# A graph network on one core: hand-offs of the attention walk moved by a slot, lane numbers read from PSUM, four scatter tables

### What does this kernel compute?

```python
def _L0(x, src, dst, w):                       # "weighted"
    return segment_sum(x[src] * w[:, None], dst, N)

def _L1(x, src, dst, W1, b1, W2, b2):          # two hops, 16 wide
    norm = dinv[src] * dinv[dst]
    z = segment_sum((x @ W1)[src] * norm[:, None], dst, N) + b1
    return segment_sum((z @ W2)[src] * norm[:, None], dst, N) + b2

def _L2(atom, bond, W, attn_l, attn_r, gamma, beta, src, dst):   # attention, 2 heads
    h_edge = ((atom[src] + bond) @ W).reshape(-1, H, D)
    el = einsum("ehd,hd->eh", h_edge, attn_l)
    er = einsum("nhd,hd->nh", (atom @ W).reshape(-1, H, D), attn_r)
    s = leaky_relu(el + er[dst], 0.2)
    ex = exp(s - segment_max(s, dst, N)[dst])
    alpha = ex / segment_sum(ex, dst, N)[dst]
    h = segment_sum(h_edge * alpha[..., None], dst, N).mean(axis=1)
    return relu(batch_norm(h) * gamma + beta)

def _L3(x, w, beta, eps, row=src, col=dst):    # sums by SOURCE, unsorted
    ea = w / sqrt(segment_sum(w * w, row, N))[row]
    a = softmax_by(row, beta * ea)             # self loops with weight 1
    return (1 + eps) * xn + segment_sum(a[:, None] * xn[col], row, N)

x = layernorm(x + _L0(...)); x = layernorm(x + _L1(...))
x = layernorm(x + _L2(...)); x = layernorm(x + _L3(...))
```

### Which lines change?

Five parts, in one diff.

- Attention walk: the score one-hots are made one group ahead; the score add and the four sums of a group are done by VectorE one slot later; gathered rows are freed by the three row operations of a group (`edge_sums`), not by the score add; the index fill waits for the gathers; heading runs 11 slots behind instead of 8, and the softmax steps are spread over slots 0 to 10 instead of 0 to 6. The small softmax results move from `pb` to `hist` in PSUM.
- The lane numbers (and, in the weighted sum, two vectors) are copied to PSUM before the walks, and VectorE's comparisons read them there.
- Four scatter tables instead of eight; the rest of the scatter walk is unchanged in text, with `TABLES` in its waits.
- `finish` reads the parts (now 8) from two queues into three buffers.

```diff
-TABLES = 8
+TABLES = 4
-LAG = 8
+LAG = 11
...
+        lanes_near = pb[:, 0:P]
+        v_near = pb[:, P:P + 2 * F]
...
# sum_by_lane, VectorE
-                            lanes_free[:, :].unsqueeze(1).to_broadcast([P, GROUP, P]),
+                            lanes_near.unsqueeze(1).to_broadcast([P, GROUP, P]),
...
-                                    v_rows[:, 0:2, :].unsqueeze(1).to_broadcast([P, GROUP, 2, F]),
+                                    v_near.rearrange("p (h f) -> p h f", h=2).unsqueeze(1)
+                                    .to_broadcast([P, GROUP, 2, F]),
...
-                                        hi[:, j, :], lanes_free[:, 0:NB], scratch[:, bass.ds(at + (S + j), 1)],
+                                        hi[:, j, :], lanes_near[:, 0:NB], scratch[:, bass.ds(at + (S + j), 1)],
...
# attention walk, GpSimd
-                gathers(block, walk_no, d.nodes2, XW, s.scored, 0)
+                gathers(block, walk_no, d.nodes2, XW, s.edge_sums, 0, 3)
...
# attention walk, VectorE
+                    def score_onehots(g):
+                        half, place = g // 2 % 2, g % 2
+                        if place == 0:
+                            dve.wait_ge(s.lane_loaded[half], lanes_due)
...
+                        nc.vector.tensor_scalar(
+                            onehot2[:, place * GROUP:(place + 1) * GROUP, :].rearrange("p s e -> p (s e)"),
+                            bcast2[:, half, place * GROUP * P:(place + 1) * GROUP * P], lane_id[:, 0:1], None,
+                            ALU.is_equal).then_inc(s.lane_onehots, 1)
...
                     def slot(chunk, g, scoring, softening, heading):
                         hc, hg = headed(chunk, g)
+                        if (scoring or last) and not first:
+                            dve.wait_ge(s.er_ready, er_due)
+                            dve.reg_add(er_due, er_due, 1)
+                            place = slice((g - 1) % NG * GROUP, (g - 1) % NG * GROUP + GROUP)
+                            to = raw[:, (chunk.number if g else chunk.number - 1) % 2, :, place]
+                            dve.wait_ge(s.edge_sums, chunk(3 * NG, 3 * g + 12))
+                            nc.vector.tensor_tensor(
+                                to, to, pa[:, (g + 1) % 2 * 512:(g + 1) % 2 * 512 + 2 * GROUP]
+                                .rearrange("p (s h) -> p h s", h=2),
+                                ALU.add).then_inc(s.scored, 1)
                         if scoring:
-                            dve.wait_ge(s.er_ready, chunk(NG, g + 1))
-                            nc.vector.tensor_scalar(
-                                onehot2[:, place * GROUP:(place + 1) * GROUP, :].rearrange("p s e -> p (s e)"),
...
+                            score_onehots(g + 1)
...
                         if heading:
                             dve.wait_ge(s.head_matmuls, matmuls_due)
                             dve.reg_add(matmuls_due, matmuls_due, GROUP)
                             head_onehots(hc(CS, (hg + 1) * GROUP), (hg + 1) % 2)
+                            if not (chunk.i is None and chunk.number == 1 and g == LAG):
+                                sums_in(*((hc, hg - 1) if hg else (hc.before(1), NG - 1)))
+                            if hg == 0:
+                                rescale(hc)
...
-                            dve.wait_ge(s.edge_sums, chunk(3 * NG, 3 * (g + 1)))
-                            dve.wait_ge(s.er_ready, chunk(NG, g + 3))
-                            nc.vector.tensor_tensor(
-                                to, to, pa[:, g % 2 * 512:g % 2 * 512 + 2 * GROUP].rearrange("p (s h) -> p h s", h=2),
-                                ALU.add).then_inc(s.scored, GROUP)
-                        if heading:
-                            dve.wait_ge(s.head_matmuls, matmuls_due)
-                            for j in range(GROUP):
-                                nc.vector.tensor_tensor(to, to, sums[:, (hg * GROUP + j) % SUMS, 0:2 * FX],
-                                                        ALU.add).then_inc(s.head_adds, 1)
                         if softening and g == 0:
                             boundaries(chunk.before(1))
+                        if softening and g == 1:
                             within_rows(chunk.before(1))
-                        if softening and g == 2:
+                        if softening and g == 4:
                             across_rows(chunk.before(1))
-                        if softening and g == 3:
+                        if softening and g == 6:
                             less_maxima(chunk.before(1))
...
# attention walk, ScalarE
-                            act.wait_ge(s.scored, chunk(CS, RING + g * GROUP))
+                            for q in range(RING // GROUP):
+                                act.wait_ge(s.gathered[q], gathers_due)
+                            act.reg_add(gathers_due, gathers_due, 16 * GROUP)
                             fill_idx(act, src_col, span(chunk(CS, g * GROUP + RING), RING), (g // 4 + 1) % 2)
...
# finish
+            def bring_in(engine, of_engine):
+                for m, (t, h) in enumerate(parts):
+                    if m % 2 != of_engine:
+                        continue
+                    if m >= 3:
+                        engine.wait_ge(s.finish_used, m - 2)
+                    of = d.scattered[t][h * half_blocks * P:(h + 1) * half_blocks * P, :]
+                    to = scratch[:, (m % 3) * words:(m % 3 + 1) * words]
+                    engine.dma_start(to.rearrange("p (b f) -> p b f", f=FX),
+                                     of.rearrange("(b p) f -> p b f", p=P)).then_inc(s.finish_in[m % 3], 16)
```

More of the change, by code:

```diff
@@ L259, in build @@
         s.finish_used = sem("finish_used")
-        s.finish_in = [sem(f"finish_in{h}") for h in range(2)]
+        s.finish_in = [sem(f"finish_in{h}") for h in range(3)]
         s.proj_out = sem("proj_out")
@@ L520, in walk, with vectors_to_psum, _, lanes_to_psum @@
             n.batch += 3 * len(batches)
+        def vectors_to_psum():
+            with nc.Block() as block:
+                @block.scalar
+                def _(act):
+                    nc.scalar.copy(v_near, v_rows[:, 0:2, :].rearrange("p h f -> p (h f)")).then_inc(s.act, 1)
+                    n.act += 1
+                    act.wait_ge(s.act, n.act)
+        def lanes_to_psum():
+            with nc.Block() as block:
+                @block.scalar
+                def _(act):
+                    nc.scalar.copy(lanes_near, lanes_free[:, :]).then_inc(s.act, 1)
+                    n.act += 1
+                    act.wait_ge(s.act, n.act)
         CH = max(c for c in range(1, 8) if NB % (2 * c) == 0)
@@ L634, in span, with block_numbers @@
             return slice(at, at + length) if isinstance(at, int) else bass.ds(at, length)
-        def block_numbers(engine, at):
+        def block_numbers(engine, at, length=RING):
             return nc.values_load_multi_w_load_instructions(
-                walk_sb[0:1, span(at, RING)], engines=[engine], min_val=0, max_val=NB - 1,
+                walk_sb[0:1, span(at, length)], engines=[engine], min_val=0, max_val=NB - 1,
                 skip_runtime_bounds_check_because="steps less tiles, which lies within the blocks")[1]
@@ L646, in tile_numbers, with gathers @@
                 skip_runtime_bounds_check_because="a count of tiles, which lies within them")[1]
-        def gathers(block, walk_no, table, width, freed, freed_base):
+        def gathers(block, walk_no, table, width, freed, freed_base, per_group=GROUP):
             @block.gpsimd
@@ L654, in _ @@
                 pool.reg_mov(filled, 2 * walk_no * ITS + 1)
-                pool.reg_mov(free, freed_base + GROUP)
+                pool.reg_mov(free, freed_base + per_group)
                 with pool.Fori(0, ITS) as _i:
@@ L662, in _ @@
                             pool.wait_ge(freed, free)
-                            pool.reg_add(free, free, GROUP)
+                            pool.reg_add(free, free, per_group)
                         pool.indirect_dma_start(
@@ L974, in within_rows @@
                         dve.wait_ge(s.soft_pe, chunk(4, 9))
-                        nc.vector.tensor_scalar(fwd, pb[:, 0:P], 0.2, None, ALU.mult).then_inc(s.soft_dve, 1)
+                        nc.vector.tensor_scalar(fwd, hist[:, 0:P], 0.2, None, ALU.mult).then_inc(s.soft_dve, 1)
                         dve.wait_ge(s.soft_dve, chunk(soft_steps, soft_steps + 5))
-                        nc.vector.tensor_tensor(score, pb[:, 0:P], fwd, ALU.max).then_inc(s.soft_dve, 1)
+                        nc.vector.tensor_tensor(score, hist[:, 0:P], fwd, ALU.max).then_inc(s.soft_dve, 1)
                         dve.wait_ge(s.soft_dve, chunk(soft_steps, soft_steps + 6))
@@ L1039, in _ @@
                     blocks = [None]
-                    lanes_due, rows_due, bonds_due, matmuls_due, adds_due = (
```

(85 more changed lines are left out.)

53 lines of the change are left out of this document (24 added, 29 removed).

### Where does the old version spend its time?

One profiled execution on the slowest core, in us unless ns is written; L12 is line 12 of the kernel. 1 busy time (PEld: TensorE's weight loads), 2 busy tenths in 40 slices (PEclk: granted clock), 3 DMA queues, 4 the chain that ended last, 5 costly groups with the idle time before them and its releaser, 6 DMA issues. The chain is left out here.

```text
span 25880.0 us, 312150 instructions
## 1 busy us (share of the span) xinstructions
PE 12890.0 (50%) x55406; PEld 11991.7 (46%) x55407; DVE 11198.2 (43%) x36562; ACT 3866.6 (15%) x15454; POOL 18537.3 (72%) x16795
## 2 busy tenths in 40 slices
PE   2333333677777733333335555555554444444442
PEld 2333333566666633333335555555544444444442
DVE  4555555555555555555554444444451111111112
ACT  1222222000000000000002333333321111111111
POOL 6777777677777777777756555555538888888885
PEclk6555555555555555555555555555555555555555
DMA  3222222100000022222223333333325555555555
GB/s 54 51 51 51 51 51 51 43 6 6 6 6 6 6 56 58 58 58 58 58 53 84 81 81 81 80 80 81 81 53 89 86 88 87 87 87 87 87 87 96
DMA packets 2305328, 1567.97 MB, mean 61 GB/s; under 512 B 1827144, under 2 KB 1975368, under 8 KB 2304808
## 3 DMA queue, kind: packets, MB, share of 16 engines
q1 hardware_dynamic: 1366506, 1162.56, 15.8%
q0 software_dynamic: 908352, 397.61, 15.1%
q10 hardware_dynamic: 29952, 3.42, 0.1%
HBM read 1409.83 MB, written 152.12 MB: 60 GB/s over the span
## 5 line engine op out<-in xcount | busy, mean ns | idle before, releaser
L664 POOL DMA_INDIRECT rows<-hop,idx x6656 | 6602.7, 992 | 2092.9 <-issue 2092.0
L1283 POOL DMA_INDIRECT scattered<-rows,idx x3328 | 5259.1, 1580 | 1046.5 <-issue 888.1
L813 PE MATMUL sums<-rows,onehot 128*128 128x16 f32 x13312 | 3134.2, 376 | 3966.3 <-DMA rows<-hop,idx 3833.3
L664 POOL DMA_INDIRECT rows<-nodes,idx x3328 | 3237.3, 973 | 2439.6 <-DVE bcast L1096 1496.3
L813 PEld LDWEIGHTS sums<-rows,onehot 128*128 128x128 f32 x13312 | 2963.6, 328 | 4252.2 <-DVE acc L776 2530.2
L664 POOL DMA_INDIRECT rows<-in_x,idx x3328 | 3328.6, 1000 | 1064.8 <-issue 994.1
L776 DVE TENSOR_TENSOR acc<-acc,sums 128x16 f32 (+1 forms) x9984 | 1884.6, 189 | 4846.8 <-PE sums L813 3543.4
L1322 PE MATMUL pa<-side,onehot 128*128 128x65 f32 x6656 | 1630.5, 424 | 3194.9 <-ACT side L1368 3193.5
L1322 PEld LDWEIGHTS pa<-side,onehot 128*128 128x128 f32 x6656 | 1486.8, 328 | 3329.3 <-ACT side L1368 1792.0
L813 PE MATMUL sums<-side,onehot 128*128 128x65 f32 x6656 | 1614.5, 421 | 2751.8 <-ACT side L693 2572.3
L1306 DVE TENSOR_TENSOR onehot<-bcast,src_col 128x512 f32<-128x512 f32 x832 | 576.3, 693 | 5183.7 <-PE pa L1322 5183.7
(11 more groups left out here) (250 smaller groups left out, 13108.5 us busy)
## 6 DMA issues: line engine op xcount, KB each, us to landing
bcast<-src_rows SPq DMA_DIRECT2D x832, 512.0 KB, 4.6
bcast<-lane SPq DMA_DIRECT2D x832, 512.0 KB
onehot<-in_edge_attr SPq DMA_DIRECT2D x3328, 32.0 KB
rows<-hop,idx POOLq DMA_INDIRECT x6656
scratch<-in_edge_attr SPq DMA_DIRECT2D x3328, 32.0 KB
rows<-in_x,idx POOLq DMA_INDIRECT x3328
rows<-nodes,idx POOLq DMA_INDIRECT x3328
scattered<-rows,idx POOLq DMA_INDIRECT x3328, 3.2
```

The lines of the kernel that those rows point to most:

```text
L664: pool.indirect_dma_start(out=rows[:, k % RING, 0:width], out_offset=None, in_=table, in_offset=bass.IndirectOffsetOnAxis(ap=idx[:, k:k + ...
L813: nc.tensor.matmul(sums[:, j % SUMS, 0:width], onehot[:, j % (2 * GROUP), :], of, start=True, stop=True).then_inc(s.matmuls, 1)
L1283: pool.indirect_dma_start(out=d.scattered[t], out_offset=bass.IndirectOffsetOnAxis(ap=idx[:, k:k + 1], axis=0), in_=rows[:, k % RING, 0:FX ...
```

### How fast was the old version?

| what | value |
|---|---|
| median of the timed runs | 25,870.35 us |
| profiled execution, its own time | 25,881.81 us |
| span of that execution | 25,880.0 us |
| TensorE busy (matmul) / VectorE / ScalarE / GpSimd | 12,890 / 11,198 / 3,867 / 18,537 us |
| granted TensorE clock, mean | 0.506 of full speed |
| attention walk, from 14,000 to 18,000 us: GpSimd / TensorE / VectorE busy | 2,298 / 2,386 / 1,896 us |
| scatter, from 21,000 to 24,000 us: GpSimd busy | 2,516 us |
| reading the tables back | from 25,674 to 25,795 us |

### Did it help?

New time over old: 0.9284, so faster.

The kernel after takes 24,016.6 us, the median of four runs (24,015.15 to 24,020.32), beside 25,868.41 us for the kernel before (four runs): a ratio of 0.9284, interval 0.9268 to 0.9300, 1852 us less. The forecast was 24,390 us, with a range from 23,950 to 24,800.

A forecast was written before the change was run, and what follows sets the result against it. The prediction took GpSimd's gathers, 5.1 us a slot, to bound the attention walk once VectorE and TensorE overlap. Its terms, 1260 + 150 + 66 = about 1480 us less, gave 24,390 us, range 23,950 to 24,800.

The forecast's parts named there:

- The hand-offs let the engines overlap: Attention walk: one-hots a slot ahead and adds a slot late overlap VectorE and TensorE; 1260 us less over 832 slots.
- GpSimd's 5.1 us: Attention walk: four gathers of 972 ns with 0.30 us between them, 5.1 us a slot, should bound the slot.
- The 0.15 us a slot: Attention walk: allowance for stalls at softmax steps, taking the slot from GpSimd's 5.1 us to 5.25 us.
- the 50 ns a gather: Sums by lane: mean gather 992 ns against 0.94 us undisturbed, some 500 us over 9984 gathers; 150 us counted as regained.
- Four tables read back in half the time: Reading tables back at the end: eight parts instead of 16 take half of 111 us, 56 us less.
- 10 us less for the clears: Clearing the scatter tables: the four clears saved were to give some 10 us.
- The two queues and three buffers: Reading tables back: they add little if the transfers already fill the DMA engines.
- The scatter itself does not move: Scatter walk: 1580 ns and 3.2 us to landing is below the 7.5 us in which four tables come round.
- The prediction's rival: Scatter walk: landings 8 us or more after issue hold GpSimd at 2.4 us a step, losing 1700 us; slower, chance 0.04.

### Why was the prediction nearly right, and where it was short?

The main cause of the 1852 us is that the attention walk was a serial chain between VectorE and TensorE and is now bound by GpSimd's issuing of gathers: its gathers take 4215 us instead of 5564, 1349 us less. The second cause is the three sums by lane, 483 us less. In the kernel before, from 14,000 to 18,000 us, VectorE waited for both of TensorE's matmul groups (559.5 us for the scores, 1066.7 us for the sums), while TensorE waited 1316.5 us for VectorE's one-hots:

```profile
L1115 DVE TENSOR_TENSOR acc<-acc,sums 128x130 f32 x2364 | 688.2, 291 | 1342.6 <-PE sums L1199 1066.7 <-DVE acc L1115 274.6 <-issue 1.2
L1096 DVE TENSOR_TENSOR bcast<-bcast,pa 128x8 f32<-128x8 f32 x591 | 96.9, 164 | 566.6 <-PE pa L1185 559.5 <-DVE bcast L1092 7.1
```

The change moved two hand-offs: VectorE makes the score one-hots one group ahead, and it does the score add and the four sums one slot late. With both moves undone and all else kept, the gathers of the walk took 5402 us and the kernel 25,216 us. So 1187 us of the 1349 hang on the hand-offs. The other 162 us lie between that kernel and the one before, which differ in the lag, the spacing of the softmax steps, the early freeing and the PSUM operands together. One plain slot is as long in either (6.15 and 6.14 us), so, if these slots stand for the rest, they lie in the slots with softmax steps. Which of these edits brought them stays open; the early freeing alone, put into the kernel before, changed nothing (ratio 1.0003).

**The hand-offs let the engines overlap and GpSimd's 5.1 us sets the slot; 1260 us less.** Right, but for the freeing of the rows. The slot takes 5.07 us (4214.6 over 832), and VectorE waits for rows, not GpSimd for VectorE. The 0.15 us a slot that I had allowed for stalls at the softmax steps did not come; the same walk with the steps at their old close spacing took only 4238 us. The prediction took one-hots ahead and late adds as one remedy. They are two, and either is enough to bring the slot down to GpSimd's time: without the late adds the kernel took 24,017 us, without the early one-hots 24,021 us. One slot of slack at either place lets the other engine go on, as one slot of each trace shows. Without the late adds, TensorE began its score matmuls at 15,054.40 us and went on to its sums, and VectorE came to the score add only at 15,059.25 us. Without the early one-hots, VectorE made the next score one-hots at 15,057.23 us, while TensorE was at its sums (15,056.12 to 15,058.20 us). The prediction also read GpSimd's idle time as a wait for the score add, and counted on rows that come free before it. With the rows freed before the add and nothing else changed, the kernel before took as long as ever, with the same 1.1 ms of waiting in 4 ms: GpSimd waited for the slot to come round.

**Reading the lane numbers from PSUM gives back a part of the 50 ns a gather; I counted 150 us.** This is the term that was mis-sized, and most of the shortfall (333 of 372 us): the three sums by lane fell by 188 + 295 = 483 us. The mean gather fell from 1000 to 944 ns in the weighted sum and from 992 to 948 in the hops, to within a few ns of the undisturbed 0.94 us. Nearly the whole excess was the contention, and I had priced less than a third of it. With these operands alone read from SBUF again, the kernel took 593 us more: 181 and 333 in the sums and 102 in the attention walk, which is now bound by the same gathers, and 31 less in the scatter walk, on another chip. In the attention walk the mean gather is still 962 ns against a median of 944. VectorE's row operations there, such as `scratch<-scratch,rows` of 128 x 256, still take both tensors from SBUF; that they cause these 18 ns is likely but was not tried. VectorE itself gained next to nothing (692 ns for a 128 x 512 comparison instead of 699 in the mean), so a reading of VectorE's own times would have found hardly any gain.

The Trainium skill, page "SBUF — State Buffer", section "Who interferes with whom", states that a VectorE instruction with two SBUF inputs contends with a GpSimd instruction that reads SBUF, because its second input comes through the shared read interface, and that one with at most one SBUF input, outside the two-port modes, doesn't. The traces agree, for a gather whose row names `idx` in SBUF as what it reads: with one operand of each in PSUM, the longest of 3328 gathers in the weighted sum is 961 ns, against 1472 before. By that rule the whole excess of the weighted sum would go, since both kinds of two-operand instructions there were changed; and it went.

**Four tables read back in half the time, 56 us less, and 10 us less for the clears.** Right for the tables: the tail from the last scatter to the end is 60 us shorter. Wrong for the clears, which no row showed to cost time: from the first clear to the first scatter it is 39.1 us before and 38.8 after, since VectorE's work beside them takes that time anyway. The stretch from the last gather to the first scatter is 20 us shorter (308 to 288), but ahead of the clears, where the attention walk ends. The clears ahead of the scatter walk, before and after:

```profile
L1629 POOL DMA_DIRECT2D scattered<-bcast x8: 544/553/3093, 19356.4 to 19362.7; - x8
L1681 POOL DMA_DIRECT2D scattered<-bcast x4: 554/570/3093, 17511.2 to 17515.4; - x4
```

The two queues and three buffers gave nothing that can be seen, as the sum assumed. Before, the reads moved 218 GB/s with the DMA engines full; after, 207 GB/s:

```profile
25675.00:25795.00 120.00, 0.00 (x0) 0.00 (x0) 52.15 (x15) 0.00 (x0) 0.00 (x0) 0.50 1.06 218
```

```profile
23867.00:23930.00 63.00, 0.00 (x0) 0.00 (x0) 24.64 (x8) 0.10 (x4) 0.00 (x0) 0.50 1.02 207
```

(The columns are the stretch, its length, the busy time of TensorE, its weight loads, VectorE, ScalarE and GpSimd, the granted clock, the busy share of the DMA engines, and GB/s.)

**The scatter itself does not move.** Nearly: it grew by 40 us, 0.6%. The prediction's rival was that late landings of the scatters hold GpSimd back once there are only four tables, at a price of 1700 us (its total of 26,150 us is some 60 us more than 24,390 + 1700). That didn't come. The median scatter lands after 3.3 us, well within a round of four tables; the longest took 23.7 us, against 16.2 before. GpSimd's waits before the scatters, first before and then after (us in total, times, longest):

```profile
POOL scattered L1283 <- ACT rows L1356: 96.9, 213, 32.3
POOL scattered L1283 <- DMA scattered<-rows,idx: 61.6, 202, 0.3
```

```profile
POOL scattered L1334 <- ACT rows L1408: 124.5, 212, 34.0
POOL scattered L1334 <- DMA scattered<-rows,idx: 77.9, 237, 1.3
```

They grew by 28 and 16 us. On a single chip, the kernel before with rows freed early took 6264 us for the scatters with eight tables, and three kernels with four tables took 6280 to 6288, so part of the 40 us may be the chip's. There the two waits together were 172 us with eight tables and 174, 168 and 189 us with four, so they don't explain even that difference. What does differ everywhere is the longest wait for a landed scatter: 0.3 us in both kernels with eight tables, 0.7 to 1.3 us in the six with four. A small cost of the four tables is likely, but a kernel with eight tables and all else as after was not tried, so its size is not shown.

### What carries over to other kernels?

When two engines hand work to and fro in each step and neither is full, look for one place where a hand-off can be moved a step apart. Here the first such move reached the next floor, GpSimd's gathers, and the second gained nothing more. Where GpSimd issues DMAs and is that floor, compare the mean of its instructions with their median. In the sums by lane the excess beside VectorE instructions with two SBUF operands was worth its full amount times the count, and one operand in PSUM took it back but for some 4 ns (56 ns a gather in the weighted sum, 44 in the hops). The instruction named as ending a wait need not be the cause: here GpSimd's wait kept its 1.1 ms when it was given an earlier instruction to wait for.

### What did the runs show of the hardware?

- VectorE comparisons of four small tiles (128 x 98, one tensor and two scalars) took 1.05 us with the tensor in SBUF and 1.23 us with it in PSUM, while the two-tensor comparison of 128 x 512 took 0.69 us from either.
- The scatter walk's one-hots still read SBUF alone, and its scatters keep their mean of 1580 ns against a median of 1553 and a longest of 2051 ns. That this is the same stretch is likely but was not tried.
- A single scatter-add landed after 23.7 us at the longest, seven times the median of 3.3 us; the longest was 23.6 or 23.7 us in all six kernels with four tables, and 16.2 and 16.4 us in the two with eight.
- The stretch falls on GpSimd far more than on VectorE. In the sums by lane the longest comparison of 128 x 512 (median 692 ns) was 768 ns with both tensors in SBUF and 693 with one in PSUM; the longest gather (median 944 ns) was 1472 ns and, in the weighted sum after, 961.
